# Values of two head pairs in a row on TensorE, projections one pair later, and another order in the last batch

## The diff under test

The values of pairs j-1 and j are multiplied one after the other at every odd j, into two halves of one PSUM bank, and their outputs are copied together. There are eight slots of transposed probabilities instead of four. A batch projects the pairs 0 to 5 of the next batch at its pairs 2 to 7, and its own pairs 6 and 7 at its pairs 0 and 1. The input transposes move from pair 0 to pair 1. In the last batch the values stay one pair at a time, the experts' constant products and the table's steps move, and each early tile's row number is read just before that tile's load.

```diff
-TSLOTS = 4
+TSLOTS = 8
...
-            early_at = [sp.value_load(tile_row[0:1, k:k + 1], min_val=0, max_val=PADROW) for k in range(EARLY)]
-            sp.wait_ge(padded, 16 * (E + 1))
-            sp.wait_ge(scattered, 16 * (NT - QT))
             for k in range(EARLY):
-                sp.dma_start(tile_in[:, k], sorted_rows[bass.ds(early_at[k], P), :]).then_inc(tile_loaded[k], 16)
+                at = sp.value_load(tile_row[0:1, k:k + 1], min_val=0, max_val=PADROW)
+                if k == 0:
+                    sp.wait_ge(padded, 16 * (E + 1))
+                    sp.wait_ge(scattered, 16 * (NT - QT))
+                sp.dma_start(tile_in[:, k], sorted_rows[bass.ds(at, P), :]).then_inc(tile_loaded[k], 16)
...
-                    if not last:
-                        if j > 0:
-                            keep_q(8 * (b + 1) + j - 1, j - 1)
-                            keep_kv(8 * (b + 1) + j - 1, j - 1)
+                    if j < 2 and not first:
+                        keep_q(8 * b + PAIRS - 2 + j, PAIRS - 2 + j)
+                        keep_kv(8 * b + PAIRS - 2 + j, PAIRS - 2 + j)
+                    if j >= 2 and not last:
+                        keep_q(8 * (b + 1) + j - 2, j - 2)
+                        keep_kv(8 * (b + 1) + j - 2, j - 2)
...
-                    keep_oT(b, 8 * b + j, j)
+                    if last:
+                        keep_oT(b, 8 * b + j, j, 8 * b + j + 1)
+                    elif j % 2 == 1:
+                        for i in (j - 1, j):
+                            keep_oT(b, 8 * b + i, i, 8 * b + j + 1)
...
-                wait(dve, pv_done, p - 1)
+                wait(dve, pv_done, p + 1 - TSLOTS // 2)
...
-                if here == 6 * REST_AT - 1:
+                if here == EMPTY_AT:
...
-                if here == 6 * REST_AT + 5:
+                if here == REST_AT:
...
-                        last = mm(ps_o[h * DK:(h + 1) * DK, t * P:S],
+                        last = mm(ps_o[h * DK:(h + 1) * DK, lo + t * P:lo + S],
...
-                    if not last and j > 0:
-                        project_q(b + 1, j - 1)
-                        project_kv(b + 1, j - 1)
+                    if j < 2 and not first:
+                        project_q(b, PAIRS - 2 + j)
+                        project_kv(b, PAIRS - 2 + j)
+                    if j >= 2 and not last:
+                        project_q(b + 1, j - 2)
+                        project_kv(b + 1, j - 2)
...
-                        if j < 2:
-                            empty_products(j)
-                        if j == REST_AT:
+                        if j == 2:
+                            norm_transposes(b - 1, b + 1)
+                            empty_products(0)
+                            empty_products(1)
+                        if j == 3:
                             rest_product()
-                    values(p, j)
-                    if last and j > 0:
-                        last_projection(j - 1)
-                    if last and j == 1:
-                        norm_transposes(b - 1, b + 1)
+                        values(p, j, p)
+                        if j == 0:
+                            mean_of(b)
+                        if j == 2:
+                            last_projection(0)
+                        if j >= 2:
+                            last_projection(j - 1)
+                    elif j % 2 == 1:
+                        values(p - 1, j - 1, p - 1)
+                        values(p, j, p - 1)
...
-                    if j == 0 and not last:
+                    if j == 1 and not last:
                         input_transposes(b + 1)
...
-                elif first:
-                    project_kv(b + 1, 7)
-                    output_projection(b)
-                    project_q(b + 1, 7)
                 else:
                     output_projection(b)
-                    project_q(b + 1, 7)
-                    project_kv(b + 1, 7)
...
-REST_AT = 4
-LAST_NORM = {0: (0,), 1: (1,), 2: (2, 3), 3: (4, 5), 4: (6, 7), 5: (8, 9), 6: (10, 11), 7: (12, 13), 8: (14,), 9: (15,)}
+EMPTY_AT, REST_AT = 16, 20
+LAST_NORM = {0: (0,), 1: (1, 2, 3), 2: (4, 5), 3: (6, 7), 4: (8, 9), 5: (10, 11), 6: (12, 13), 7: (14, 15)}
...
-LAST_TABLE = {24: (0, 1), 25: (2, 3), 26: (4, 5), 27: (6, 7)}
+LAST_TABLE = {28: (0, 1, 2, 3), 30: (4, 5, 6, 7)}
```

More of the change, by code:

```diff
@@ L547, in keep_kv, with keep_oT @@
                              bank[:, S:2 * S].rearrange("p (t n) -> p t n", t=QT), ACT.Copy).then_inc(v_kept, 1)
-            def keep_oT(b, p, j):
-                act.wait_ge(pv_done, p + 1)
+            def keep_oT(b, p, j, done):
+                act.wait_ge(pv_done, done)
                 wait(act, wo_done, b)
-                s.activation(o_T[:, j, :], ps_o[:, 0:S], ACT.Identity,
+                s.activation(o_T[:, j, :], ps_o[:, j % 2 * S:(j % 2 + 1) * S], ACT.Identity,
                              bias=bias_T[:, 2 * PAIRS + j:2 * PAIRS + j + 1]).then_inc(oT_kept, 1)
@@ L575, in keep_wvo, with keep_mean @@
                              ).then_inc(blind_kept, 1)
-            def keep_mean(b, bank=ps_w):
+            def keep_mean(b):
                 act.wait_ge(mean_done, b + 1)
-                s.activation(ctx_mean[:, :], bank[:, 0:P], ACT.Copy).then_inc(mean_kept, 1)
+                s.activation(ctx_mean[:, :], ps_mean, ACT.Copy).then_inc(mean_kept, 1)
             def keep_y(b):
@@ L608, in batch @@
                     if j == (5 if first else 0 if last else 1):
-                        keep_mean(b, ps_q if last else ps_w)
+                        keep_mean(b)
                     if j == (6 if first else 1 if last else 2):
                         keep_y(b)
-                    keep_oT(b, 8 * b + j, j)
-                    if last and j == REST_AT + 1:
+                    if last:
[3 more added lines that the diff above has]
+                            keep_oT(b, 8 * b + i, i, 8 * b + j + 1)
+                    if last and j == 4:
                         act.wait_ge(rest_ready, 1)
                         act.dma_start(rest_rows[:, :], rest[:, :]).then_inc(rest_stored, 16)
+                    if last and j == 5:
+                        act.wait_ge(rest_stored, 16)
+                        act.dma_start(rest_all[:, :, :], rest_rows.rearrange("e d -> (e d)").partition_broadcast(P)
+                                      ).then_inc(rest_loaded, 16)
+                    if last and j == 5:
                         act.wait_ge(early_table_ready, 1)
@@ L619, in batch @@
                             early_w1(tile)
[L620 to L623, removed]
+                    if last and j == 6:
                         for tile in range(2, 5):
                             early_w1(tile)
-                    if j == 0 and not last:
+                    if j == 1 and not last:
                         keep_inT(b + 1)
-                if not last:
-                    keep_q(8 * (b + 1) + 7, 7)
-                    keep_kv(8 * (b + 1) + 7, 7)
             def expert_of(tile):
@@ L1322, in transpose_probs, with values @@
                 last.then_inc(probT_done, 1)
-            def values(p, j):
+            def values(p, j, kept):
                 pe.wait_ge(probT_kept, 2 * p + 2)
                 pe.wait_ge(v_kept, p + 1)
-                wait(pe, oT_kept, p)
+                wait(pe, oT_kept, kept)
+                lo = j % 2 * S
                 for t in range(QT):
@@ L1393, in mean_of @@
                 mm(ps_mean, ctx_sum[:, :], mean_w[:, :]).then_inc(mean_done, 1)
[L1395 to L1399, removed]
             def mean_through_wvo(b):
@@ L1457, in batch @@
                         wv_through_wo()
-                    if last and j == 0:
-                        last_mean()
                     if j == (5 if first else 1) and not last:
@@ L1471, in batch @@
                             ranks(b - 1)
-                        if j < 2:
-                            empty_products(j)
-                        if j == REST_AT:
-                            rest_product()
-                    values(p, j)
-                    if last and j > 0:
-                        last_projection(j - 1)
-                    if last and j == 1:
-                        norm_transposes(b - 1, b + 1)
+                        if j == 2:
[3 more added lines that the diff above has]
+                        if j == 3:
+                            rest_product()
+                        values(p, j, p)
[8 more added lines that the diff above has]
+                        values(p, j, p - 1)
                     if last and j == 2:
                         router(b - 1)
-                    if j == 0 and not last:
+                    if j == 1 and not last:
                         input_transposes(b + 1)
```

## The program it belongs to

```python
def attn(queries, keys, values):            # S = 256 queries; causal, so 256 keys count
    q = (queries @ Wq + bq).reshape(b, sq, H, DK).transpose(0, 2, 1, 3)    # H = 16, DK = 64
    k = (keys @ Wk + bk).reshape(b, sk, H, DK).transpose(0, 2, 1, 3)
    v = (values @ Wv + bv).reshape(b, sk, H, DV).transpose(0, 2, 1, 3)
    scores = jnp.einsum('bhqd,bhkd->bhqk', q, k) / jnp.sqrt(jnp.float32(DK))
    scores = jnp.where(mask[:, None, None, :], NEG_INF, scores)
    scores = jnp.where(causal[None, None], NEG_INF, scores)
    out = jnp.einsum('bhqk,bhkd->bhqd', jax.nn.softmax(scores, axis=-1), v)
    return out.transpose(0, 2, 1, 3).reshape(b, sq, H * DV) @ Wo + bo

def ffn(x):                                  # E = 8 experts, 128 -> 512 -> 128
    indices = jnp.argmax(jax.nn.softmax(x @ Wr + br, axis=-1), axis=-1)
    out = jnp.zeros_like(x)
    for i in range(E):
        mask = (indices == i).astype(x.dtype)[..., None]
        h = jax.nn.relu((x * mask) @ W1[i] + b1[i])
        out = out + (h @ W2[i] + b2[i])
    return out

x = x + jnp.tanh(g_xattn[0]) * attn(_layernorm(x), ctx_1024, ctx_1024)    # x: 8 x 256 x 128, float32
x = x + jnp.tanh(g_ffn[0]) * ffn(_layernorm(x))
```

## Where the time went without the edit

| | |
|---|---|
| median of 3 runs (lowest to highest) | 373.57 us (372.77 to 375.61) |
| the profiled execution, its own time | 377.75 us |
| its span in the trace | 376.0 us |
| busy PE / DVE / ACT / POOL | 352.0 / 272.5 / 256.2 / 191.6 us |
| chain that ended last, by engine | PE 80%, DVE 6%, issue 4%, DMA 3% |
| of it, SPq L355 (reads of row numbers) | 1% |
| a looped batch (202.29 to 238.47) | 36.18 us, PE busy 36.18, DVE 27.39, ACT 27.53 |
| stretch of the last batch (274.60 to 308.00) | 33.40 us, PE busy 27.78, DVE 22.61, ACT 15.93 |

### Profiler output for the unedited kernel

One profiled execution on the slowest core, in us unless ns is written; L12 is line 12 of the kernel. 1 busy time (PEld: TensorE's weight loads), 2 busy tenths in 40 slices (PEclk: granted clock), 3 DMA queues, 4 the chain that ended last, 5 costly groups with the idle time before them and its releaser, 6 DMA issues.

```text
span 376.0 us, 11155 instructions
## 1 busy us (share of the span) xinstructions
PE 352.0 (94%) x2825; PEld 283.4 (75%) x2825; DVE 272.5 (72%) x1278; ACT 256.2 (68%) x931; POOL 191.6 (51%) x369
## 2 busy tenths in 40 slices
PE   7999998999999999999999999999998966968992
PEld 5777777777877887787788777877785645858992
DVE  4789993889488858776785788497837786566762
ACT  3687794878688859866876787678755445645661
POOL 6155563476356733782477257636653450335554
PEclk9999999999999999999999999999999898999998
DMA  6997220002000300030003000300008505023320
GB/s 206 255 367 195 90 89 0 3 3 89 29 0 0 101 14 0 0 115 0 0 0 115 0 0 7 123 0 0 0 28 347 217 30 155 24 83 96 102 69 12
DMA packets 21562, 27.87 MB, mean 74 GB/s; under 512 B 3649, under 2 KB 16789, under 8 KB 21536
## 3 DMA queue, kind: packets, MB, share of 16 engines
q1 hardware_dynamic: 19776, 23.85, 20.0%
q0 software_dynamic: 1504, 3.16, 2.5%
q10 hardware_dynamic: 256, 0.56, 0.7%
HBM read 19.00 MB, written 9.01 MB: 74 GB/s over the span
## 4 chain that ended last, share of the span: by engine, by line
PE 80%; DVE 6%; issue 4%; DMA 3%; ACT 2%; POOL 2%; SPq 1%; another core or an unknown queue 1%; POOLq 0%; DVEq 0%; ACTq 0%
PE ps_kv L1221 15%; PE ps_o L1221 14%; PE ps_s L1221 13%; PE ps_t L1320 12%; PE ps_w L1221 10%; PE ps_q L1221 7%; PE ps_t L1221 6%; DMA tile_in<-sorted_rows 2%; DVE masked L787 1%; POOL out L503 1%; DVE prob_T L806 1%; ACT prob L561 1%; SPq L355 1%; DMA nat<-in_ctx 1%; PE ps_w L1352 1%
## 5 line engine op out<-in xcount | busy, mean ns | idle before, releaser
L432 POOL TENSOR_SCALAR prob<-prob,row_inv 128x128 f32<-128x128 f32 (+1 forms) x256 | 104.8, 430 | 131.2 <-DVE row_inv L800 131.0
L561 ACT ACTIVATE prob<-masked,neg_max 128x128 f32<-128x128 f32 (+1 forms) x256 | 113.4, 444 | 52.9 <-DVE neg_max L787 51.3
L787 DVE CUSTOM_DVE_ANT_0 masked<-ps_s,mask_now 128x128 f32<-128x128 f32 (+1 forms) x256 | 78.9, 353 | 57.3 <-PE ps_s L1221 54.8
L806 DVE COPY prob_T<-ps_t 128x384 f32<-128x384 f32 x128 | 67.3, 548 | 1.4 <-PE ps_t L1320 1.4
L1320 PE MATMUL ps_t<-ident,prob 128*128 128x128 f32 x384 | 57.2, 284 | 3.2 <-DVE prob_T L806 3.0
L1320 PEld LDWEIGHTS ps_t<-ident,prob 128*128 128x128 f32 x384 | 41.4, 142 | 24.8 <-issue 20.8
L1221 PE MATMUL ps_s<-k_T,q_T 64*128 64x128 f32 (+1 forms) x512 | 59.6, 351 | 0.0
L1221 PE MATMUL ps_o<-prob_T,v_nat 128*64 128x256 f32 (+1 forms) x512 | 56.4, 342 | 0.0
L561 ACT ACTIVATION_READ_ACCUMULATOR prob<-masked,neg_max 128x1 f32 x256 | 47.8, 187 | 0.0
L1221 PEld LDWEIGHTS ps_o<-prob_T,v_nat 128*64 128x64 f32 x512 | 31.4, 137 | 17.4 <-issue 3.0
L503 POOL DMA_INDIRECT out<-tile_out,tile_in x23 | 23.7, 1031 | 37.2 <-DVE tile_out L1170 23.3
(11 more groups left out here) (197 smaller groups left out, 546.5 us busy)
## 6 DMA issues: line engine op xcount, KB each, us to landing
ctx_buf<-in_ctx SPq DMA_DIRECT2D x8, 768.0 KB
sorted_rows<-pad_rows SPq DMA_DIRECT2D x8, 642.5 KB
tile_in<-sorted_rows SPq DMA_DIRECT2D x24, 128.5 KB
packs<-in_L_ffn_W SPq DMA_DIRECT2D x1, 2048.0 KB
packs<-in_L_ffn_W SPq DMA_DIRECT2D x8, 256.0 KB
nat<-in_ctx SPq DMA_DIRECT2D x8, 128.0 KB, 3.6
nat<-in_x SPq DMA_DIRECT2D x1, 768.0 KB, 6.5
w_in<-in_L_xattn_Wk SPq DMA_DIRECT2D x2, 256.0 KB, 4.5
```

Of the source, the lines that this page charges most:

```text
L432: g.tensor_scalar(prob[:, slot, lo:hi], prob[:, slot, lo:hi], row_inv[:, slot, t:t + 1], 1.0, ALU.mult, ALU.mult).then_inc(prob_ready, 1)
L561: s.activation(prob[:, slot, lo:hi], masked[:, slot % 2, lo:hi], ACT.Exp, bias=neg_max[:, slot, t:t + 1], scale=-1.0, accum_out=row_sum[:, ...
L787: v.tensor_tensor_reduce(out=masked[:, slot % 2, lo:hi], in0=ps_s[slot % 2][:, lo:hi], in1=mask_now[:, lo:hi], scale=-SCALE, scalar=FLOOR, ...
L806: v.tensor_copy(prob_T[:, slot % TSLOTS, :], ps_t[slot % 2][:, 0:W3]).then_inc(probT_kept, 1)
```

## On the chip

New time over old: 0.9856, so faster.

The changed kernel took 369.19 us (median of 4 runs, 368.73 to 369.63) against 373.92 us of the kernel before in the same job (372.77 to 375.61): a ratio of 0.9856, with a 95% interval of 0.9811 to 0.9901. In a second job it took 369.49 us against 375.17 us (0.9854, 0.9803 to 0.9905). The kernel before scatters by some 5 us from run to run and the changed one by 2 us; the scatter goes with TensorE's mean granted clock. Of the 39 runs of the kernel before that stand beside the experiments, 25 at a clock of 0.973 to 0.980 have a median of 376.2 us and 14 at 0.981 to 0.986 one of 374.0 us; the changed kernel runs at 0.987 to 0.991. The profiled execution of before, 377.75 us, is a long one, so the difference of the two spans (376.0 and 367.9 us) is larger than that of the medians.

The account below looks back on a forecast made before the run. The prediction took TensorE to bound the six looped batches and the first batch. Its terms, 3.6 + 2.6 - 1 + 2.5 = 7.7 us off 373.57, with 1 us given back for slack, led to 366.9 us, range 362 to 372 us.

Parts of the forecast that it names:

- Values of two pairs in a row: In seven batches, one matmul shape change in and one out saved for every two pairs: 0.13 x 28 = 3.6 us.
- lost slack: At every second pair, scores and projections stand 0.8 us closer, leaving TensorE almost no slack: 1 us given back.
- The rival: ScalarE and VectorE cannot follow; TensorE stalls every second pair, 14 us lost, 380 us; slower by over 1%: chance 0.08.
- Two pairs' projections fewer in the first batch: First batch, bound by TensorE, loses two pairs' projections to the last: 1.31 us for one, 2.6 us won for two.
- One row number read before each load: Last batch: the first tile's load starts sooner, taking away nearly all of TensorE's 2.76 us idle: 2.5 us won.
- The last batch, 1 us lost to the projections that it takes over: Last batch gains two pairs' projections, but TensorE waits there for VectorE, so only 1 us is charged back.

## Looking back

### Why the prediction was right in its sum and wrong in its terms

The forecast was 366.9 us (362 to 372), about 7 us faster; the kernel became 4.7 to 5.7 us faster, 1.5%. The main cause is the last batch, where TensorE stood idle for 8.66 us up to the first expert product and now for 3.58 us: that product starts 31.90 us after the batch's first scores, 36.25 us before. The forecast had most of the gain in the batches ahead of it. There it expected 3.6 + 2.6 - 1 = 5.2 us, and the traces show 2.2 us, all of it from the first batch; in the last batch it expected 2.5 - 1 = 1.5 us, and they show 4.35 us. That these two errors cancel is luck.

- **Values of two pairs in a row, 3.6 us expected, less 1 us for lost slack: wrong in effect.** The change of matmul shape was sized about right, 0.13 us for every two pairs against 0.14 to 0.15 measured. The saving as a whole was under-sized, 0.52 us a batch against 0.83: with nothing waiting on either side, paired values shorten a looped batch from 36.06 to 35.23 us, 5.0 us in six batches. Four times 0.15 us of the 0.83 are the values themselves, and 0.19 us stand at the router's products, which escape a change of shape too. But as the change was made the looped batch only went from 36.18 to 36.15 us, and undoing the pairing alone brought it to 36.29 us. The step that failed is the lost slack, put at 1 us in all: it is 0.92 us a batch, 5.5 us in six.
- **The rival was named and half right.** It said that ScalarE and VectorE cannot follow where two groups of scores and projections stand closer, and stall TensorE at every second pair. They do so at two places of a batch: ScalarE copies the last queries after four exponentials while the input transposes want the bank (0.32 us), and VectorE sums the context between two maxima (0.60 us). With the copy and the sum both moved the kernel took 363.4 us, with the copy alone 367.2 and with the sum alone 365.8 us. It was an order of work and not a lack of capacity.
- **Two pairs' projections fewer in the first batch, 2.6 us: about right.** The scores behind its output projection start 2.22 us sooner. TensorE's idle time between 22 us and that output projection grew from 1.08 to 2.14 us, so the first batch too paid for new waits, which the forecast did not ask for.
- **One row number read before each load, 2.5 us: right.** With all seven read first again the changed kernel took 371.6 us, 2.1 to 2.4 us more, and TensorE waited 2.46 us for the first tile again; this part alone in the kernel before won 2.0 us (373.60 us).
- **The last batch, 1 us lost to the projections that it takes over: wrong in sign.** Together with the row numbers, four of TensorE's waits there vanished, 8.4 us in all, against 1.9 us of a new one for GpSimd and shorter others. The new places of VectorE's steps changed whom TensorE waits for, and not how long: with the normalisation's and the table's steps at their old places a wait of 2.20 us for VectorE's copies replaced those for GpSimd, TensorE's idle time was 3.27 us, and the first product came 1.98 us later because TensorE ran at a mean granted clock of 0.91 and not 1.00. That kernel took 370.6 us, 1.1 us more, but its two runs at a clock of 0.991 and 0.993 took 369.8 us. The forecast read TensorE's idle time in the last batch as room for projections, and did not ask what made it.
- **What stays open.** Of the 5.08 us of idle time that went, the row numbers explain 2.0 us (5.54 us of idle time with all seven read first, 3.58 without). The other 3 us may lie with the projections that now fill the start of the last batch, the constant products in one place and the sooner input of the rest; no run takes these apart. Nor was the clock tested as a cause by itself. It fell in the last batch of the kernel before (0.83 on the mean over 10 us, in which three groups of products took 4.0 us instead of 2.5) and not in that of the changed kernel; 14 transposes in the wait ahead of that stretch kept it at 1.00 there, but it then fell 15 us later, and no time was won.

### What to carry to other kernels

When an engine is busy all the time, grouping its work by shape pays only if the engines that feed it keep the new rhythm: after such a change look for small waits that repeat in each turn of the loop, and move the one operation that makes each of them. Here two waits shown as 0.27 us a batch hid 6 us. Where an engine is idle in a stretch, find the operation that the waiting one stands behind on the other engine before giving the idle time away. And compare busy time beside the waits: with the last batch's steps at their old places TensorE waited no longer than in the changed kernel, but was busy 2.3 us longer for the same work, at a lower clock.

### What the runs showed of the hardware that was not expected

- Sixteen matmul records with 64 output columns in a row took 1.46 us, two groups of eight apart 0.80 us each: the change of shape costs about 0.14 us for every two pairs, and a short product between values and scores costs 0.54 us where behind projections it costs 0.44.
- SyncE's reads of seven row numbers took 4.1 us in the kernel before (306.11 to 310.19), and reading one before each load won 2.0 to 2.4 us where TensorE waits for the first load.
- TensorE ran at 1.2 GHz (granted clock 0.50) for some 3 us behind a wait of 1.98 us for a tile, and at 2.4 GHz when transposes of the identity filled the wait. The Trainium skill's page "TensorE: Matmul & The Clock Gate" says under "What's actually happening" that the throttled state is the default and that activity releases it; these two traces agree. Not every wait had that effect: behind the wait of 1.54 us in the last batch of the changed kernel the granted clock stayed at 1.00. Behind a wait of 2.44 us in the kernel before with late row numbers it stayed at 1.00 too, and behind the same wait, with transposes of the identity added 15 us ahead of it, it was 0.79: in these runs the length of the wait alone does not decide it.
